# Routing in a transformer layer with a mixture of experts: scatters alone on GpSimd, both weight splits on VectorE, next rows normalised inside the second choice

**Profiler page.** How to read it: one execution, slowest core, us unless ns; L and a number is a source line. 1 busy time by engine, 2 the same in 40 slices (tenths; PEclk the granted TensorE clock), 3 DMA queues, 4 the chain that set the end, 5 groups by cost and what they waited for, 6 DMA issues and landing times. The chain is left out here.

```text
span 1652.2 us, 33234 instructions
## 1 busy us (share of the span) xinstructions
PE 1477.3 (89%) x8665; PEld 1192.3 (72%) x8666; DVE 1046.5 (63%) x3146; ACT 764.9 (46%) x2010; POOL 664.3 (40%) x842
## 2 busy tenths in 40 slices
PE   5899999999999999869998799978643999999997
PEld 5788888888888888747776677757642666666665
DVE  4777777777777777756888888886653323333332
ACT  3777777777767677733322323202321332222232
POOL 2011111111111111036886388843665555555553
PEclk9999999999999999979999999985555999999999
DMA  5544434343444343634124011115993555555552
GB/s 160 128 110 107 102 80 102 87 101 90 102 102 102 89 101 90 213 127 145 52 55 155 13 52 57 52 32 179 243 228 80 98 99 99 95 97 98 101 101 44
DMA packets 89776, 172.22 MB, mean 104 GB/s; under 512 B 26384, under 2 KB 26384, under 8 KB 88656
## 3 DMA queue, kind: packets, MB, share of 16 engines
q1 hardware_dynamic: 63584, 122.46, 27.8%
q0 software_dynamic: 18176, 35.80, 12.1%
q10 hardware_dynamic: 7920, 12.93, 3.2%
HBM read 78.10 MB, written 44.79 MB: 74 GB/s over the span
## 5 line engine op out<-in xcount | busy, mean ns | idle before, releaser
L1135 PE MATMUL ps_y<-pairs,taps 128*128 128x288 f32 x1280 | 311.1, 406 | 5.4 <-ACT q_g L1201 3.2
L1135 PEld LDWEIGHTS ps_y<-pairs,taps 128*128 128x128 f32 x1280 | 242.9, 190 | 73.2 <-issue 6.2
L853 ACT ACTIVATE probs<-neg_scores,neg_max 128x256 f32<-128x256 f32 x512 | 255.3, 505 | 25.6 <-DVE neg_max L654 25.4
L654 DVE CUSTOM_DVE_ANT_0 neg_scores<-ps_scores,alibi 128x256 f32<-128x256 f32 x512 | 194.9, 418 | 89.8 <-PE ps_scores L519 60.9
L863 ACT ACTIVATE probs_t<-ps_probs_t 128x512 f32<-128x512 f32 x208 | 124.0, 596 | 131.3 <-PE ps_probs_t L530 131.3
L1606 POOL DMA_INDIRECT out<-y_row,back x72 | 113.2, 1572 | 175.4 <-DMA out<-y_row,back 140.6
L530 PE MATMUL ps_probs_t<-ident,probs 128*128 128x128 f32 x1024 | 158.8, 279 | 9.7 <-ACT probs L853 9.7
L403 POOL COPY inv_wide<-inv_sum 128x512 f32<-128x512 f32 x32 | 20.6, 673 | 317.3 <-DVE inv_sum L670 317.3
L1993 DVE TENSOR_TENSOR st_lo<-ps_x,st_hi 128x512 fp32r<-128x512 f32 x72 | 49.8, 691 | 145.9 <-ACT st_hi L1784 145.8
L530 PEld LDWEIGHTS ps_probs_t<-ident,probs 128*128 128x128 f32 x1024 | 123.9, 143 | 23.5 <-ACT probs L853 10.1
L1166 ACT ACTIVATE q_ring<-q_g 128x512 f32 (+1 forms) x64 | 40.1, 630 | 213.7 <-DVE ps_y L1246 213.6
(11 more groups left out here) (198 smaller groups left out, 3578.7 us busy)
## 6 DMA issues: line engine op xcount, KB each, us to landing
q_stack<-q_hi SPq DMA_DIRECT2D x128, 128.0 KB, 2.3
k_stack<-k_hi SPq DMA_DIRECT2D x128, 128.0 KB, 2.3
taps<-kernel_pad SPq DMA_DIRECT2D x64, 256.0 KB, 3.1
x_in<-in_x SPq DMA_DIRECT2D x16, 512.0 KB, 3.6
q_stack<-q_lo SPq DMA_DIRECT2D x64, 128.0 KB, 2.3
k_stack<-k_lo SPq DMA_DIRECT2D x64, 128.0 KB, 2.3
x_rows<-x_mid SPq DMA_DIRECT2D x16, 512.0 KB, 3.0
ctx_g<-in_ctx_t SPq DMA_DIRECT2D x2, 4096.0 KB, 12.2
```

Of the source, the lines that this page charges most:

```text
L654: last = dve.tensor_tensor_reduce(neg_scores[h % 2][:, tt, :], ps_scores[h % 2][:, tt, :], alibi[h % 2][:, P - P * tt:P - P * tt + T], -Q_ ...
L853: last = act.activation(probs[h % 2][:, tt, :], neg_scores[h % 2][:, tt, :], ACT.Exp, bias=neg_max[par][:, h, tt:tt + 1], scale=-1.0, accu ...
L1135: last = pe.matmul(ps_y[par][:, lc, :].rearrange("p (b q) -> p b q", b=GB)[:, :, 0:PAIRS], taps[r][:, block_cols:block_cols + P], pairs[r] ...
```

**Timings so far.**

| what | value |
| --- | --- |
| median of 3 runs | 1651.71 us (1643.85 to 1652.3) |
| the profiled execution's own time | 1653.92 us |
| its span in the profile | 1652.2 us |
| PE busy over the span | 1477.3 us (89%) |
| DVE, ACT, POOL busy over the span | 63%, 46%, 40% |
| bytes that the transfers moved | 172.22 MB, mean 104 GB/s |

**Computes.**

```python
# x: (16, 256, 512) -> 4096 tokens of 512 numbers
x = x + attention(layernorm(x))
x = x + context_mixer(ctx_2048, ctx_2048, layernorm(x))
hs = layernorm(x).reshape(-1, 512)
logits = hs @ router_gate.T                       # 8 experts
probs = softmax(logits)
topk_scores, topk_idx = top_k(probs, 2)           # first and second choice
topk_scores = topk_scores / sum(topk_scores)
# every token goes through its two experts:
inter = rows_of_token @ expert_gate_up[e]         # 512 -> 2 * 256
h = up * silu(gate)
out_rows = h @ expert_down[e]                     # 256 -> 512
out = x + sum over the two choices of score * out_rows
```

**Patch.**

- `n_rows` becomes `n_row`, for one row. The four rows of the batch two further on are normalised inside `route_batch`, one behind each of four steps of the second choice. Those steps are issued with `started`, which does not wait at once; `between` puts the row in and then waits for the step.
- DVE waits for the stores of a whole set of four at its first row, since `n_stored` now has one semaphore per parity. ACT's own wait for it is gone.
- DVE's wait for `m_rstd` moves from ahead of all batches to the middle of batch b2 (rounds 1 and later).
- DVE splits both halves of an expert, half 1 right behind half 0, at the end of a batch. POOL only scatters.
- The transfers themselves, their sizes and the engines that issue them stay.

```diff
@@ gpsimd
-                def route_step(k, par, last):
-                    if not (first_round(k) and par == 0):
-                        e = batch_no(*batch_before(k, par))
-                        wait_apart(pool, w_gu_hi_ready, e * 2 + 2, passed)
-                        split_lo(pool, 1, e)
-                    scatter_pairs(k, par, last)
-
-                route_steps(pool, route_step)
-                pool.wait_ge(w_gu_hi_ready, 2 * NE)
-                split_lo(pool, 1, NE - 1)
+                route_steps(pool, scatter_pairs)
@@ scalar, route_step
-                        if not first_round(k):
-
-                            act.wait_ge(n_stored[buf], k * 16)
-                        act.dma_start(xn_view[:, ds(t, 1), :], xn_c[buf][:].unsqueeze(1)).then_inc(n_stored[buf], 16)
+                        act.dma_start(xn_view[:, ds(t, 1), :], xn_c[buf][:].unsqueeze(1)).then_inc(n_stored[par], 16)
@@ vector
+                def n_row(k, par, i):
+                    t = batch_no(k, par) * BATCH + i
+                    buf = par * BATCH + i
+                    if not first_round(k):
+
+                        dve.wait_ge(nt_done, t + 1 - 2 * BATCH)
+                        if i == 0:
+
+                            dve.wait_ge(n_stored[par], k * (BATCH * 16))
+                    dve.tensor_scalar(xn_c[buf][:], row(x_res, t), all_moments[:, ds(t, 1), 0], all_rstd[:, ds(t, 1)],
+                                      ALU.subtract, ALU.mult).then_inc(n_ready, 1)
...
+                    def started(instruction):
+
+                        steps[0] += 1
+                        instruction.then_inc(route, 1)
+
+                    def between(s, i):
+
+                        if s == 1 and not last_round(k):
+                            n_row(k + 1, par, i)
                         wait_apart(dve, route, b * ROUTE_OPS + steps[0], passed)
...
                         chain(dve.tensor_reduce(best[s][:], values, AX_X, ALU.max))
-                        chain(dve.tensor_tensor(is_best[:], values, by_token(best[s]), ALU.is_equal))
-                        chain(dve.tensor_tensor(is_best[:], is_best[:], numbers, ALU.mult))
-                        chain(dve.tensor_reduce(which[:], is_best[:], AX_X, ALU.max))
-                        chain(dve.tensor_tensor(one_hot[:, :, s, :], numbers, by_token(which), ALU.is_equal))
+                        started(dve.tensor_tensor(is_best[:], values, by_token(best[s]), ALU.is_equal))
+                        between(s, 0)
+                        started(dve.tensor_tensor(is_best[:], is_best[:], numbers, ALU.mult))
+                        between(s, 1)
+                        started(dve.tensor_reduce(which[:], is_best[:], AX_X, ALU.max))
+                        between(s, 2)
+                        started(dve.tensor_tensor(one_hot[:, :, s, :], numbers, by_token(which), ALU.is_equal))
+                        between(s, 3)
                         if s == 0:
 
                             chain(dve.scalar_tensor_tensor(rest[:], one_hot[:, :, 0, :], -3.0e38, logit, ALU.mult, ALU.add))
                             dve.sem_inc(logits_read, 1)
+                            if not first_round(k):
+
+                                dve.wait_ge(m_rstd, 1)
...
-                    if not last:
-                        n_rows(k + 1, par)
-                    route_batch(k, par)
+                    route_batch(k, par, last)
                     if not (first_round(k) and par == 0):
                         e = batch_no(*batch_before(k, par))
-                        dve.wait_ge(w_gu_hi_ready, e * 2 + 1)
-                        split_lo(dve, 0, e)
+                        for half in range(2):
+                            dve.wait_ge(w_gu_hi_ready, e * 2 + (half + 1))
+                            split_lo(dve, half, e)
...
-                dve.wait_ge(m_rstd, 1)
                 rounds(dve, ROUNDS, 2, route_step)
```

More of the change, by code:

```diff
@@ L1389, in build_decoder @@
             n_ready = sem("n_ready")
-            n_stored = [sem(f"n_stored{i}") for i in range(2 * BATCH)]
+            n_stored = [sem(f"n_stored{i}") for i in range(2)]
             nt_done = sem("nt_done")
@@ L1431, in row, with last_round @@
                 return tile[:, ds(t, 1), :].rearrange("p o e -> p (o e)")
+            def last_round(k):
+                return isinstance(k, int) and k == ROUNDS - 1
             def first_round(k):
@@ L1513, in _ @@
                     sp.wait_ge(pairs_scattered[par], ROUNDS * BATCH * TOP * 16)
-                for i in range(2 * BATCH):
-                    sp.wait_ge(n_stored[i], ROUNDS * 16)
+                for par in range(2):
+                    sp.wait_ge(n_stored[par], ROUNDS * BATCH * 16)
                 def load_pairs(kk, r, last):
@@ L1612, in _ @@
                 pool.wait_ge(tiles_known, 1)
-                for i in range(2 * BATCH):
-                    pool.wait_ge(n_stored[i], ROUNDS * 16)
+                for par in range(2):
+                    pool.wait_ge(n_stored[par], ROUNDS * BATCH * 16)
                 for r in range(AHEAD):
@@ L1818, in _, with route_batch @@
                 dve.sem_inc(st_lo_kept, ST_LO_START)
[L1820 to L1831, removed]
+                def n_row(k, par, i):
[7 more added lines that the diff above has]
+                                      ALU.subtract, ALU.mult).then_inc(n_ready, 1)
+                def route_batch(k, par, last):
                     b = batch_no(k, par)
@@ L1839, in chain @@
                         instruction.then_inc(route, 1)
+                        wait_apart(dve, route, b * ROUTE_OPS + steps[0], passed)
+                    def started(instruction):
[4 more added lines that the diff above has]
+                            n_row(k + 1, par, i)
                         wait_apart(dve, route, b * ROUTE_OPS + steps[0], passed)
@@ L1905, in route_step @@
                 def route_step(k, par, last):
-                    if not last:
-                        n_rows(k + 1, par)
-                    route_batch(k, par)
+                    route_batch(k, par, last)
                     if not (first_round(k) and par == 0):
                         e = batch_no(*batch_before(k, par))
-                        dve.wait_ge(w_gu_hi_ready, e * 2 + 1)
-                        split_lo(dve, 0, e)
-                n_rows(0, 0)
-                n_rows(0, 1)
+                        for half in range(2):
+                            dve.wait_ge(w_gu_hi_ready, e * 2 + (half + 1))
+                            split_lo(dve, half, e)
+                for par in range(2):
+                    for i in range(BATCH):
+                        n_row(0, par, i)
                 for t in range(GT, NT + 1):
@@ L1965, in _ @@
                                          turn_f[:, 0:N_TILES - 1], ALU.mult, ALU.add).then_inc(tiles_known, 1)
-                dve.wait_ge(w_gu_hi_ready, 2 * NE - 1)
-                split_lo(dve, 0, NE - 1)
+                for half in range(2):
+                    dve.wait_ge(w_gu_hi_ready, 2 * NE - 1 + half)
+                    split_lo(dve, half, NE - 1)
                 def read_pairs(kk, r):
```

**Forecast.** The prediction took a chain of waits in the routing, with no compute engine busy throughout, as the bound. Terms -4.1 - 2.9 + 0.1 - 7.1 = -14.0 us, from the median 1651.71, gave 1637.7 us, range 1630 to 1646.

**After the run.** Run time went down by 0.61%.

The changed kernel takes 1638.67 us (median of 7 runs, 1634.60 to 1645.53) against 1650.54 for the kernel before, timed beside it (7 runs, 1642.30 to 1652.43): a ratio of 0.9939, 95% interval 0.9921 to 0.9957, so a gain of 7 to 13 us. Forecast were 1637.7 us and a gain of 14.0. Timed once more on another occasion it came to 1635.01 and a ratio of 0.9927 (0.9902 to 0.9952).

The account below looks back on a forecast made before the run.

Parts of the forecast that it names:

- The start: Batches b0 and b1: without the rstd wait, b0's choice comes 5.4 us earlier and b1's 4.1 us earlier, 4.1 gained.
- The rival that the early start is only waited off later: Start's 4.1 us and the middle's gain vanish in later waits: 1644.7 us, no measurable change; chance 0.10.
- The middle: Batches b2 to b5: less work behind each store landing saves 1.45 us a batch; half taken, 2.9 gained, bounds 0 to 7.6.
- the transfers bound the middle: Rival for b2 to b5: transfers set the pace, rounds keep their length, the middle gains nothing: 1640.6 us; chance 0.20.
- the term of 0.1 lost: Splits all on DVE: hidden in b1 to b5, exposed in b7, partly offset by an earlier weight request; net 0.1 us lost.
- The cover: In b1 to b5 DVE's added split ends before the row stores land; without that it would cost 6.2 us.
- The end: From b7's choice to the last scatter's landing: 18.1 us instead of 25.2, since POOL no longer splits; 7.1 gained.
- Landing 3.08: After b7, the last scatter was taken to land 3.08 us after its issue, part of the 18.1 us.
- The delays beside DVE: After b7, two DVE splits and three list steps were to slow POOL's scatters by 2.8 us in all.
- the rival that rested on it: Landings keep their length, the middle gains 5.8 us, and unhindered scatters let the end gain 9.9: 1632.0 us; chance 0.16.
- The slower rival: Earlier loads and stores get ahead of row stores, adding 6.4 us to each of four landings: 1660.4 us; chance 0.04.
- the prediction's sign: The prediction would be wrong if row stores took 14 us or more to land.

Follow-up runs that it names:

- f_after: The changed kernel itself, unaltered, timed again on another occasion: 1635.01 us, ratio 0.9927 to the kernel before.
- f_no_rows: The changed kernel with rows normalised ahead of the choice as before; rstd wait moved, both splits on DVE: 1632.67 us timed, ratio 0.9916.
- e1_rstd: The kernel before with only DVE's wait for rstd moved to rounds 1 and later: 1646.28 us, one execution; routing 145.4 us.
- f_no_rows_down: The changed kernel with rows ahead of the choice as before and w_down of experts 2 to 7 requested early: 1631.76 us timed, ratio 0.9904.
- e5_late_split: The changed kernel with DVE's two splits of the last expert held until all scatters have landed: 1636.97 us, one execution.
- e8_no_rows: The changed kernel with rows ahead of the choice as before, rstd wait moved and both splits on DVE: 1629.87 us, one execution.
- after: The first trace of the changed kernel: routing 137.9 us; the kernel timed at 1638.67 us, ratio 0.9939.
- r_after: The changed kernel run once more, unaltered, to see how far a trace repeats: 1637.25 us, one execution; routing 140.2 us.
- e4_no_splits: The changed kernel with the splits put back as before, half 1 on POOL: 1648.18 us, one execution; routing 147.1 us.
- f_down_early: The changed kernel with w_down of experts 2 to 7 (3 MB) requested right behind that of expert 1: 1626.12 us timed, ratio 0.9875.

**Why the prediction was right, and which terms were not.**

The time (1637.7 forecast, 1638.67 and 1635.01 measured) and the direction were right; of the four terms, start and end were about right. What the term for the rows counted on was worth nothing measurable, and the splits, priced at a small loss, gained in its place by the traces. That the two roughly cancel is luck: timed beside f_after, the change without its rows (f_no_rows) was worth 16.5 us, where the terms without the middle's 2.9 add up to 11.1.

**The start: right, 5.1 us for 4.1, shown by e1_rstd.** The wait for rstd was the bound and nothing took its place. The three traces of the changed kernel and all others with the wait moved put b1 at 30.6 or 30.7 us, but for f_no_rows_down, where early loads delay it to 33.1. b0's choice came 6.4 earlier (5.4 forecast): the four rows stretched it less than the 1.3 us taken, and in b2 the moved wait cost nothing, as said. The rival that the early start is only waited off later falls: e1_rstd keeps it to the choice of b5 (91.1 us behind the first row, before 96.8; one trace) and to the end of the routing.

**The middle: right in mechanism, not in effect.** Behind a landing now stand 2.2 to 2.5 us (2.8 forecast) instead of 4.24, as the choice lies under the landing. But the step "the middle saves 1.45 a batch; I take half: 2.9" fails in what reaches the end. Between b1 and b5 the traces with the rows inside average 2 us below those without, with POOL's splits (58.8 against 60.7) as with DVE's (55.5 against 57.6). Between b5 and b7 the kernels with both splits on DVE give it back: 23.1 with rows (four traces, e5_late_split's included), 20.7 without (three). The bytes in these traces (those with both splits on DVE) say why it may be so: with the rows inside, 13.2 to 13.6 MB move between b1 and b5 and 5.5 to 6.0 between b5 and b7; without, 13.8 to 14.0 and 5.1 to 5.2. What the shorter rounds did not carry was still to be carried. Timed, the rows are worth nothing measurable. So for this part the rival "the transfers bound the middle" was the better forecast: the same bytes at 1.07 to 1.08 of the queues' time. The step itself named the doubt, that a shorter round may lengthen each landing, and the traces lean that way: on the chains the landings are 8.9 to 13.3 us in three traces of the changed kernel and 7.0 to 10.5 in e8_no_rows and f_no_rows, and the medians over the row stores whose landing the profile tells are 8.4, 7.9 and 7.7 us with the rows inside (after, r_after, f_after), 7.6 and 6.8 without (e8_no_rows, f_no_rows). That 357 GB/s went through at a like share, which I held against the rival, did not help, for in the middle that share again carried only 247. The two-by-two comparison shows that the rows' gain depends on when 3 MB of loads travel (5.6 us with the early request, nothing without). That full transfers in the middle are what holds it back fits this, but is argued in part, since some of the 5.6 us arises before b1.

**Splits: the term of 0.1 lost was mis-sized.** The cover held (b4 above), but I priced only DVE's added work and the request of the last half, and not what POOL's splits did to b1 to b5. Without them this stretch is shorter by about 3 us, without the rows (57.6 on average against 60.7) as with them (55.5 against 58.8). The sign is the same in every pair of kernels that differ in the splits alone, the size is within the scatter of single traces. e4_no_splits' chain shows the way in that kernel: a half is requested only behind POOL's split of the one before. That this cost the kernel before its time in the middle too is argued, not shown, since its chain runs through row stores there.

**The end: right, 5.4 us for 7.1** (6.9 in both r_after and f_after). Scatters no longer stand behind splits; e4_no_splits, in which they do, shows that this one part is worth 9 to 11 us there beside the others. "First scatter 3.3 us after the choice" left out 0.66 for scatters of an earlier batch that had not landed. "Landing 3.08" was taken from one row: it was 5.67, 4.63, 3.69 in three traces of the changed kernel, longest where loads still ran beside it (e5_late_split above). The delays beside DVE were 1.4 us instead of 2.8 (1238.19 - 1227.90 = 10.3 from the first scatter to the last, 8.9 undisturbed): the split at 1231.46 was running when one scatter began, and none began under the second split until its last 0.12 us, so one was stretched and not two. The prediction's 0.87 for each split took a single row for a rule; more of it in the last section. Together 0.6 - 1.4 + 2.6 = 1.8, which makes 19.9 of 18.1. The list was ready at 16.0 (17.4 forecast) and did not end last.

**The sum** overstated the gain: 14.0 against 11.9 by medians and about 10 by the ratio (12 in the second timing). The time fitted better because the kernel before, timed beside it, had a median 1.2 us lower than the one from which I subtracted.

**The rule.** The scatters beside DVE's splits took 1.81 and 1.80 us, the one right behind the second of them 0.97. By the Trainium skill (SBUF — State Buffer, section "Who interferes with whom") a `tensor_tensor` with two SBUF inputs should, by what the section marks as inferred, have left them at 0.97. The trace disagrees again, as in the earlier trace rows; the rival that rested on it (scatters unhindered, 1632.0) did not come.

**The slower rival** (row stores land later) had its price of 6.4 us a landing, and 4.2 would have decided it. Beside the 10.92 of before, the landings on the chains of the three traces took 8.9 to 13.3, so it did not come; nor did one of 14 us, the prediction's sign.

What stays open: whether the loads beside it cause the long last landings, and how much of the 5.6 us the middle gives. Splitting each expert's weights a batch earlier, and storing `out` earlier, were not tried.

**What to carry to other kernels.**

When a round waits for its own stores and the transfers are full in that stretch, taking work out of the round may gain nothing until bytes are taken out of the stretch as well, as here; look for a hole ahead of it and request there what has no other condition. Then see who waits for a store in that hole: here the early loads cost the kernel with rows ahead of the choice 2.4 us before b1, in one trace. A helper engine's work between two of its urgent steps is priced by what it delays on its own queue, not by its duration on the engine that takes it over. A stage length from one trace is not a number with which to compare kernels, unless several traces of one kernel have shown how far it repeats.

**What was not expected of the hardware.**

- One kernel's routing took 131.7, 137.9 and 140.2 us in three traces, while its step to b1 was 30.7 in each; and the routing began anywhere from 1104.0 to 1116.6 us in the traces of these kernels, in code that is the same in all.
- The landing of the last scatter took 2.3 to 6.1 us; over 4.2 only in the four traces in which loads still ran beside it, one of them (e5_late_split, 5.86) with no split beside it.
- In f_down_early a share of 1.03 of the queues' time carried 354 GB/s at the start of the routing, and one of 1.04 carried 238 in its middle (above):

```profile
1108.70:1124.70 16.00, 15.12 (x73) 14.91 (x74) 14.85 (x50) 3.58 (x6) 2.32 (x13) 0.51 1.03 354
```

- Whether a scatter on POOL is slowed by DVE's work beside it depended on which of the two began first. Scatters that began before a split took 0.97 or 0.98 us, all 97 of them in 14 traces. Of those that began while a split was running and had more than 0.13 us of it left, 64 ended 0.84 or 0.85 us behind the split's end; the other 15 had begun within 0.04 us of its start and took 0.97. In the lines of the changed kernel above, the scatter at 1216.91 began under the split that ends at 1217.88 and itself ended at 1218.72; the one at 1219.02 began 0.01 us ahead of the next split and took 0.97.
- A normalised row can hold a scatter in the same way, for less time as it is shorter. In f_after one began under a row that ends at 1198.83 and ended at 1199.67:

```profile
1198.51 1.16 POOL L1564 DMA_INDIRECT row_table<-pair_rows,dest  x1 [0.30 <-issue]
```

```profile
1198.28 0.55 DVE L1820 TENSOR_SCALAR xn_c<-x_res,all_moments,all_rstd 128x512 f32 x1 [0.92 <-PE ps_x L1624]
```

In b4 of the changed kernel a scatter began 0.04 us behind a row and took 0.97:

```profile
1183.72 0.97 POOL L1564 DMA_INDIRECT row_table<-pair_rows,dest  x1 [0.30 <-issue]
```

```profile
1183.68 0.54 DVE L1820 TENSOR_SCALAR xn_c<-x_res,all_moments,all_rstd 128x512 f32 x1
```
